# Fewer, larger operations in a local-attention stage, and new step orders for four segments of a software pipeline

**Profiler page.** How to read it: one execution, slowest core, us unless ns; L and a number is a source line. 1 busy time by engine, 2 the same in 40 slices (tenths; PEclk the granted TensorE clock), 3 DMA queues, 4 the chain that set the end, 5 groups by cost and what they waited for, 6 DMA issues and landing times.

```text
span 2491.8 us, 50055 instructions
## 1 busy us (share of the span) xinstructions
PE 1848.2 (74%) x19185; PEld 1124.4 (45%) x19185; DVE 1608.1 (65%) x2723; ACT 1385.3 (56%) x1959; POOL 747.4 (30%) x884
## 2 busy tenths in 40 slices
PE   4637676978788786978788787969688776686555
PEld 3324333644445454545445454535454444343434
DVE  5446557587675967587676857597767853663433
ACT  3516455656566655667465665667475644464332
POOL 1100014143331425142333315142333323333341
PEclk8968778989899898989899898989899887788878
DMA  4000000000000000000000000000000000000000
GB/s 119 1 4 2 1 5 1 2 1 2 11 1 2 1 11 2 2 1 2 10 2 1 1 11 2 2 1 2 10 2 1 2 5 1 1 1 5 1 1 5
DMA packets 20875, 14.77 MB, mean 6 GB/s; under 512 B 6819, under 2 KB 19469, under 8 KB 20621
## 3 DMA queue, kind: packets, MB, share of 16 engines
q1 hardware_dynamic: 20621, 11.32, 1.6%
HBM read 9.21 MB, written 2.10 MB: 5 GB/s over the span
## 4 chain that ended last, share of the span: by engine, by line
PE 45%; DVE 18%; issue 16%; ACT 9%; DVEq 6%; POOLq 3%; ACTq 3%; POOL 1%; DMA 0%; SPq 0%
PE ring L1103 10%; PE ring L1180 6%; DVE neg_max L923 4%; PE ring L1311 4%; ACT fbig L615 4%; PE ring L1165 3%; PE ring L1314 3%; PE ring L1388 3%; PE ring L1154 3%; DVEq L1014 2%; PE ring L1368 2%; PE ring L1269 2%; DVE bbig L1016 2%; PE ring L1352 2%; ACT bbig L615 2%
## 5 line engine op out<-in xcount | busy, mean ns | idle before, releaser
L615 ACT ACTIVATE fbig<-ring 128x1024 f32<-128x1024 f32 (+2 forms) x640 | 687.6, 1118 | 167.1 <-PE ring L1103 66.2
L923 DVE TENSOR_REDUCE neg_max<-ring 128x2 f32<-128x1024 f32 x512 | 609.3, 1218 | 172.0 <-PE ring L1144 114.6
L615 ACT ACTIVATE bbig<-ring 128x1024 f32<-128x1024 f32 x192 | 189.6, 1022 | 211.5 <-PE ring L1103 135.2
L569 POOL TENSOR_TENSOR lrn<-lss,neg_half 128x16 f32<-128x16 f32 x64 | 190.4, 2974 | 380.5 <-DVE lss L1007 365.5
L1154 PE MATMUL ring<-fbig 59*128 59x512 bf16 (+1 forms) x1024 | 210.8, 426 | 79.3 <-ACT fbig L615 57.6
L1180 PE MATMUL ring<-fbig,v_all 128*32 128x256 f32 x4096 | 258.0, 394 | 13.4 <-ACT fbig L615 6.7
L1103 PE MATMUL ring<-ident,bbig 128*128 128x128 f32 x585 | 120.4, 370 | 177.4 <-DVE bbig L1016 157.6
L1165 PE MATMUL ring<-fbig 59*128 59x512 bf16 (+1 forms) x1024 | 203.0, 408 | 59.5 <-ACT lprob L615 32.1
L573 POOL TENSOR_TENSOR bbig<-bbig,rot_s 128x256 f32<-128x256 f32 x256 | 220.4, 891 | 0.0
L615 ACT ACTIVATE lprob<-ring,lneg 128x128 f32<-128x128 f32 x512 | 139.0, 383 | 144.3 <-DVE lneg L1027 130.7
L497 POOL TENSOR_TENSOR rstd<-mv,neg_half 128x4 f32<-128x4 f32 x48 | 48.9, 1019 | 476.2 <-DVE mv L826 476.2
(11 more groups left out here) (163 smaller groups left out, 3479.2 us busy)
## 6 DMA issues: line engine op xcount, KB each, us to landing
x_next<-in_x SPq DMA_DIRECT2D x8, 256.0 KB, 3.3
out<-yb SPq DMA_DIRECT2D x8, 256.0 KB, 2.8
wl_qkv<-in_wl_qkv SPq DMA_DIRECT2D x1, 1536.0 KB
w<-in_w SPq DMA_DIRECT2D x1, 682.0 KB
rot_c<-in_rot_c SPq DMA_DIRECT2D x2, 256.0 KB
rot_s<-in_rot_s SPq DMA_DIRECT2D x2, 256.0 KB
wl_o<-in_wl_o SPq DMA_DIRECT2D x2, 256.0 KB
fbig<-in_alibi_b SPq DMA_DIRECT2D x1, 256.0 KB, 6.1
```

Of the source, the lines that this page charges most:

```text
L569: G.tensor_tensor(lrn[:, t, :], lss[:, t, :], neg_half[:, 0:16], ALU.pow).then_inc(lrn_ready, 1)
L615: return nc.scalar.activation(dst, src, func, **k)
L923: release(V.tensor_reduce(neg_max[:, g, t, 2 * pr:2 * pr + 2], take(a, "s1", *i)[:].rearrange("p (m s) -> p m s", m=2), op=ALU.max, axis=A ...
```

**Starting point.**

- time, median of 3: 2495.57 us (2494.83 to 2498.28)
- the profiled execution's own time: 2493.65 us
- span of the profiled execution: 2491.8 us
- TensorE (PE) matmul busy: 1848.2 us, 74%
- VectorE (DVE) busy: 1608.1 us, 65%, 2723 instructions
- ScalarE (ACT) busy: 1385.3 us, 56%
- GpSimd (POOL) busy: 747.4 us, 30%
- granted TensorE clock, mean: 0.87

**Reference program.**

```python
def rotary_xpos(q, k):
    ...
    q = q * cos * scale + rotate_half(q) * sin * scale
    k = k * cos / scale + rotate_half(k) * sin / scale
    return (q, k)
def local_attention(q, k, v):          # 8 heads of 64, windows of 64
    ...
    attn = jax.nn.softmax(sim, axis=-1)
    out = jnp.einsum('bhwij,bhwjd->bhwid', attn, bv)
...
x = _layernorm(x + _L0_attn_ref(x, ...), axis=-1)
x = _layernorm(x + _L0_ffn_ref(x, ...), axis=-1)
x = _layernorm(x + _L1_attn_ref(x, ...), axis=-1)
x = _layernorm(x + _L1_ffn_ref(x, ...), axis=-1)   # two local layers, l2norm(q), l2norm(k)
```

**Patch.** Four strings of digits and three groups of operations. The orders of FIRST and the lists of steps stay. SECOND and NEXT get strings of their own; ORDER and LAST_ORDER get other digits. In the "qk" step VectorE's two multiplications with the cosines become one over both sides (q and k), and GpSimd's four with the sines become two; in LAST one of these two is done by VectorE. In the "pv" step VectorE's two reciprocals become one and its two multiplications become one, each reading both banks of the PSUM buffer.

```diff
-ORDER = ("0002000220000000020002020000203020000200200003000232020030003002000030000000003002300030003000300003"
-         "0000433000300030000404000400444014000400212200000001200011200200101102032000201020320320100000002003"
-         "000330200003020033000310003010034003300000300130000000401400040001041000044004004404")
-LAST_ORDER = ("2222222222323323233232333334333344444444222222232222332233233233233433334444444444")
+ORDER = ("0002000220000000200020002000200032002000200033200230000020003032000000030000000200300030000300003000"
+         "0030430300030030000404004000444014001042010211201000002002000001200102030020000201203200000030023022"
+         "000300010330023003000300103000131004003000300010000030013004004000000041404044004404")
+SECOND_ORDER = ("0000000000000000000000000000000000000000000000000000000000000000000000000000000000000000000000100000"
+         "1000000001000110101000000000000010000000001000000000001000000000000000000000000010000100100010010010"
+         "00")
+NEXT_ORDER = ("2020022002223220220003322033203320333030034033003000340444444040020022000002000022023222320322333020"
+         "300020300003033000000304030300000300000300000000040000040000040000404440444")
+LAST_ORDER = ("2222222322232322333322333333334333344444444222222232223232233233233233333433334444444444")
...
-        SECOND = Segment(interleaved([ATT[0] + ATT[1], FFN] + NO_BACK, ORDER), FIRST.after(1))
+        SECOND = Segment(interleaved([ATT[0] + ATT[1], FFN], SECOND_ORDER), FIRST.after(1))
         BOTH = Segment(interleaved([ATT[0] + ATT[1], FFN] + BACK, ORDER), SECOND.after(1))
-        NEXT = Segment(interleaved([absent(ATT[0]) + ATT[1], absent(FFN)] + BACK, ORDER), BOTH.after(seqs - 2))
+        NEXT = Segment(interleaved([ATT[1], []] + BACK, NEXT_ORDER), BOTH.after(seqs - 2))
         LAST = Segment(interleaved([[], []] + BACK, LAST_ORDER), NEXT.after(1))
...
                     G.tensor_tensor(lrn[:, t, :], lss[:, t, :], neg_half[:, 0:16], ALU.pow).then_inc(lrn_ready, 1)
-                    for half in range(2):
-                        for side in range(2):
-                            G.tensor_tensor(
-                                lsq[:, t % 2, side, :, 32 * half:32 * half + 32],
-                                lqk[:, t % 2, side, :, 32 - 32 * half:64 - 32 * half],
-                                rot_s[:, l, t, side, 32 * half:32 * half + 32].unsqueeze(1).broadcast_to([P, LH, 32]),
-                                ALU.mult)
+                    for half in range(1 if seg is LAST else 0, 2):
+                        to, of = slice(32 * half, 32 * half + 32), slice(32 - 32 * half, 64 - 32 * half)
+                        G.tensor_tensor(lsq[:, t % 2, :, :, to], lqk[:, t % 2, :, :, of],
+                                        rot_s[:, l, t, :, to].unsqueeze(2).broadcast_to([P, 2, LH, 32]), ALU.mult)
                     pool.drain().then_inc(lsin_ready, 1)
...
-                        for side in range(2):
-                            V.tensor_tensor(lrs[:, t % 2, side], lqk[:, t % 2, side],
-                                            rot_c[:, l, t, side, :].unsqueeze(1).broadcast_to([P, LH, LD]), ALU.mult)
+                        V.tensor_tensor(lrs[:, t % 2], lqk[:, t % 2], rot_c[:, l, t].unsqueeze(2).broadcast_to([P, 2, LH, LD]), ALU.mult)
                         dve.drain()
                         V.tensor_scalar(lss[:, t, :], lss[:, t, :], 1e-24, None, ALU.max).then_inc(lss_ready, 1)
+                        if seg is LAST:
+                            dve.drain()
+                            to, of = slice(0, 32), slice(32, 64)
+                            V.tensor_tensor(lsq[:, t % 2, :, :, to], lqk[:, t % 2, :, :, of],
+                                            rot_s[:, l, t, :, to].unsqueeze(2).broadcast_to([P, 2, LH, 32]), ALU.mult)
+                            dve.drain()
...
-                        for m in range(2):
-                            o4 = o[:, 512 * m:512 * m + 4 * (LD + 1)].rearrange("p (h d) -> p h d", d=LD + 1)
-                            V.reciprocal(lrsum[:, 4 * m:4 * m + 4], o4[:, :, LD])
+                        o4 = o[:].rearrange("p (m c) -> p m c", m=2)[:, :, 0:4 * (LD + 1)].rearrange("p m (h d) -> p m h d", d=LD + 1)
+                        inverse = lrsum[:].rearrange("p (m h) -> p m h", m=2)
+                        V.reciprocal(inverse, o4[:, :, :, LD])
                         dve.drain()
-                        for m in range(2):
-                            o4 = o[:, 512 * m:512 * m + 4 * (LD + 1)].rearrange("p (h d) -> p h d", d=LD + 1)
-                            last = V.tensor_tensor(lo[:, 4 * m:4 * m + 4], o4[:, :, 0:LD],
-                                                   lrsum[:, 4 * m:4 * m + 4].unsqueeze(2).broadcast_to([P, 4, LD]), ALU.mult)
+                        last = V.tensor_tensor(lo[:].rearrange("p (m h) d -> p m h d", m=2), o4[:, :, :, 0:LD],
+                                               inverse.unsqueeze(3).broadcast_to([P, 2, 4, LD]), ALU.mult)
                         release(last, *L, "pv", t)
```

More of the change, by code:

```diff
@@ L59 @@
          "11111111111111")
-ORDER = ("0002000220000000020002020000203020000200200003000232020030003002000030000000003002300030003000300003"
-         "0000433000300030000404000400444014000400212200000001200011200200101102032000201020320320100000002003"
-         "000330200003020033000310003010034003300000300130000000401400040001041000044004004404")
-LAST_ORDER = ("2222222222323323233232333334333344444444222222232222332233233233333433334444444444")
+ORDER = ("0002000220000000200020002000200032002000200033200230000020003032000000030000000200300030000300003000"
[6 more added lines that the diff above has]
+         "300020300003033000000304030300000300000300000000040000040000040000404440444")
+LAST_ORDER = ("2222222322232322333322333334333344444444222222232223232233233233333433334444444444")
 LOCAL_FRONT = [("qk", 0), ("qk", 1), ("ro", 0), ("rT", 0), ("v", 0), ("qk", 2), ("ro", 1), ("rT", 1), ("qk", 3), ("ro", 2), ("rT", 2),
@@ L125, in interleaved @@
     assert len(order) == sum(len(s) for s in streams)
-    return [(step[0], step[2]) for step in order if step is not None]
-def absent(steps):
-    return [None] * len(steps)
+    return [(step[0], step[2]) for step in order]
 class Segment:
@@ L210, in build @@
         BACK = [head_steps(), local_steps(), foot_steps()]
-        NO_BACK = [absent(s) for s in BACK]
         WEIGHTS = weight_steps()
         FIRST = Segment(interleaved([ATT[0], FFN, [], [], [], WEIGHTS], FIRST_ORDER), [1] + [0] * (RING - 1) + [1])
-        SECOND = Segment(interleaved([ATT[0] + ATT[1], FFN] + NO_BACK, ORDER), FIRST.after(1))
+        SECOND = Segment(interleaved([ATT[0] + ATT[1], FFN], SECOND_ORDER), FIRST.after(1))
         BOTH = Segment(interleaved([ATT[0] + ATT[1], FFN] + BACK, ORDER), SECOND.after(1))
-        NEXT = Segment(interleaved([absent(ATT[0]) + ATT[1], absent(FFN)] + BACK, ORDER), BOTH.after(seqs - 2))
+        NEXT = Segment(interleaved([ATT[1], []] + BACK, NEXT_ORDER), BOTH.after(seqs - 2))
         LAST = Segment(interleaved([[], []] + BACK, LAST_ORDER), NEXT.after(1))
@@ L220, in build @@
         assert place(("l", 0, "xT")) < place((1, "xT")) and place((0, "norm")) < place((1, "xT")) < place(("f", "q1", 0))
+        place = SECOND.order.index
+        assert place((0, "norm")) < place((1, "xT")) < place(("f", "q1", 0))
+        place = NEXT.order.index
+        assert place(("l", 0, "xT")) < place((1, "xT"))
         ident = sb("ident", [P, P])
```

**Forecast.** Waits between engines in the common step order were taken to bound the full turn, one tile's rotation chain LAST. Savings of 12 + 8 + 15 + 6 = 41 us gave 2455 us, range 2415 to 2488.

**Outcome.** New time over old: 1.0233, so slower.

The change makes the kernel slower: 2553.19 us (2550.86 to 2556.03, 4 runs) against 2495.2 us, a ratio of 1.0233 with a 95% interval of 1.0215 to 1.0251. The forecast was 2455 us, 2415 to 2488.

The account below looks back on a forecast made before the run.

Parts of the forecast that it names:

- for the full turn, whose digits move little, I estimate 1 us more per turn: Six full turns, new step order: a further saving of 1 us per turn, 6 us in all.
- The way to the other side: Full turn: TensorE step behind a later result costs 7 to 10 us per turn, ending 2500 to 2515; slower: 0.06.
- Joined operations save about 0.43 us of VectorE per tile, 12 us in all: VectorE's joined cosines, "pv" products, reciprocals: 0.43 us per tile, 3.4 per full turn; perhaps 12 us with new orders.
- 5 us for certain: Certain part of the joined-operations saving, from VectorE holding 18% of the chain that ended last.
- LAST: 8 us forecast: LAST: half the sines move to VectorE beside GpSimd's power, about 1.5 us less per tile over 8 tiles; 8 us taken.
- SECOND, NEXT: 15 us forecast: New orders in SECOND (199 us) and NEXT with LAST (some 470 us): 2 to 3% saved, 15 us.

**Why the prediction was wrong.**

**The main cause is the new order of the full turn, worth 54 to 59 us.** The median with everything new was 2553.2 us; with the old full-turn string alone put back it was 2499.1, from ten times that spread from 2493.4 to 2514.6, so that this difference is known to some 15 us. With separate operations, where the times spread less, the new string makes 2531.7 us out of 2472.9. The rest adds up by the medians: new strings for SECOND, NEXT and LAST alone, the segments around the six full turns, -21 us (2494.1 to 2472.9), joined operations on top of these +26 us (to 2499.1), new full-turn string +54 us (to 2553.2).

**The step that failed is "for the full turn, whose digits move little, I estimate 1 us more per turn".** It named a saving of 6 us. The profile gave no ground for either size or sign: it showed that waits in the common order set the turn, and a string that differs at 106 of its 284 digits was read as one that moves little. The turn grew by 13.5 us, of which the new string alone makes 9.4 to 9.5 (276.5 to 285.9 us with separate operations, 280.6 to 290.1 with joined ones). The way to the other side, a step of TensorE behind a later result for 7 to 10 us a turn, was named rightly and of the right size. Its end at 2500 to 2515 us counted on the other savings, and being slower at all got a chance of 0.06.

How digits cost time can be read where the lag starts, in a block of 31 digits near the middle of the turn. There the new string puts the feed-forward's last rounding ahead of the layer's last add, and its transpose and three gate steps ahead of and between the second attention's transposes. TensorE (start, us, engine, line, and in brackets idle time and what ended it), first before, then after; the loads that mark the turn are at 913.91 and 929.62 us:

```profile
1071.57 0.66 PE L1103 MATMUL ring<-ident,yb 128*128 128x128 f32 x4 [0.78 <-DVE yb L1069]
1074.40 5.40 PE L1311 MATMUL ring<-wl_qkv,xTb 128*128 128x512 f32 x8 [2.17 <-ACTq L718]
1079.64 3.74 PE L1103 MATMUL ring<-identb,aug 128*128 128x128 bf16 x64
1083.88 0.39 PE L1154 MATMUL ring<-fbig 51*128 51x512 bf16 x2 [0.51 <-ACT fbig L615]
```

```profile
1090.74 0.66 PE L1106 MATMUL ring<-ident,yb 128*128 128x128 f32 x4 [2.34 <-DVE yb L1072]
1092.93 3.78 PE L1314 MATMUL ring<-wl_qkv,xTb 128*128 128x512 f32 x4 [0.91 <-ACTq L719]
1096.51 3.54 PE L1272 MATMUL ring<-wguT,fbuf 128*128 128x352 f32 x8
1099.89 1.88 PE L1314 MATMUL ring<-wl_qkv,xTb 128*128 128x512 f32 x4
1108.38 0.60 PE L1157 MATMUL ring<-fbig 51*128 51x512 bf16 x4 [1.45 <-DVE fbuf L967]
```

The rounding on VectorE now lies between the layer's last matmul and its last add. TensorE's transposes of the sum `yb` wait 2.34 us for that add instead of 0.78. Before, the eight projections of the local layer's first two tiles run in one piece. After, eight gate matmuls stand between them, and the second tile's start 170.3 us behind the load instead of about 163. VectorE, before and then after:

```profile
1070.83 0.69 DVE L1069 TENSOR_TENSOR yb<-ring,yb 128x512 f32<-128x512 f32 x1 [0.98 <-PE ring L1395]
1081.84 1.22 DVE L1002 TENSOR_REDUCE lss<-bbig 128x16 f32<-128x1024 f32 x1 [0.31 <-ACTq L730]
1084.45 1.22 DVE L923 TENSOR_REDUCE neg_max<-ring 128x2 f32<-128x1024 f32 x1
```

```profile
1090.00 0.68 DVE L1072 TENSOR_TENSOR yb<-ring,yb 128x512 f32<-128x512 f32 x1
1098.76 1.22 DVE L1003 TENSOR_REDUCE lss<-bbig 128x16 f32<-128x1024 f32 x1 [2.90 <-ACTq L731]
1103.81 1.22 DVE L1003 TENSOR_REDUCE lss<-bbig 128x16 f32<-128x1024 f32 x1 [1.47 <-ACTq L731]
1108.81 2.36 DVE L924 TENSOR_REDUCE neg_max<-ring 128x2 f32<-128x1024 f32 x2 [0.49 <-PE ring L1157]
```

The add comes 160.4 us behind the load instead of 156.9. VectorE idles 2.9 and 1.5 us for what ScalarE makes of these tiles' projections; before, the rounding filled the first of these waits. The second attention's run of maxima, 1.2 us each, begins 179.2 us behind the load instead of 170.5 (1108.81 - 929.62 and 1084.45 - 913.91). With these 31 digits put back in the kernel after, the time fell by 31 us, to 2522.1; with the 117 digits behind them put back instead, by 37 us, to 2516.5. The two do not simply add up, as the whole string is worth 54 us. With the 31 digits alone made new, the kernel before became 19 us slower (2512.9 us). So the loss sits in at least two places; the second, and the digits ahead of the block, were not taken further apart.

**"Joined operations save about 0.43 us of VectorE per tile, 12 us in all" failed in size and in sign: they cost 26 us, or 22 beside the new full-turn string.** By the medians of kernels with the old full-turn string and the other three new, VectorE's joined operations with LAST's moved product make 18 of the 26 us (2472.9 to 2491.3), the joined sines 8 (to 2499.1). Three things were wrong.

First, the size. Durations of two instructions in a row overlap, and their means cannot simply be added. The timeline has them in pairs. Before:

```profile
985.92 1.28 DVE L1004 TENSOR_TENSOR bbig<-bbig,rot_c 128x512 f32<-128x512 f32 x2
1001.07 0.25 DVE L1032 RECIPROCAL lrsum<-ring 128x4 f32<-128x4 f32 x2 [0.42 <-PE ring L1352]
1001.40 0.76 DVE L1036 TENSOR_TENSOR lo<-ring,lrsum 128x256 f32<-128x256 f32 x2
```

Joined, in the kernel with only the old full-turn string put back:

```profile
943.60 1.21 DVE L1004 TENSOR_TENSOR bbig<-bbig,rot_c 128x1024 f32<-128x1024 f32 x1
1003.12 0.21 DVE L1037 RECIPROCAL lrsum<-ring 128x8 f32<-128x8 f32 x1 [0.42 <-PE ring L1355]
1003.40 0.69 DVE L1039 TENSOR_TENSOR lo<-ring,lrsum 128x512 f32<-128x512 f32 x1
```

That is 0.07 + 0.04 + 0.07 = 0.18 us per tile, not 0.43, and 1.4 us in a turn, not 3.4. The "5 us for certain" were taken from VectorE's 18% of the chain that ended last; such a share is no floor, since the chain changes with the change.

Second, GpSimd's joined sines were not priced in the full turn. VectorE's products with two SBUF inputs and GpSimd's products do not run at the same time, and the one that starts later waits for the other to end. The same tile in turn 3, VectorE and then GpSimd. Before:

```profile
955.43 1.21 DVE L1013 TENSOR_TENSOR bbig<-bbig 128x1024 f32<-128x1024 f32 x1
956.72 1.58 DVE L1016 TENSOR_TENSOR bbig<-bbig,lrn 128x1024 f32<-128x1024 f32 x1
955.59 4.66 POOL L573 TENSOR_TENSOR bbig<-bbig,rot_s 128x256 f32<-128x256 f32 x4
```

With all operations joined and the old full-turn string:

```profile
954.05 2.03 DVE L1018 TENSOR_TENSOR bbig<-bbig 128x1024 f32<-128x1024 f32 x1
956.15 2.12 DVE L1021 TENSOR_TENSOR bbig<-bbig,lrn 128x1024 f32<-128x1024 f32 x1
953.75 3.45 POOL L577 TENSOR_TENSOR bbig<-bbig,rot_s 128x512 f32<-128x512 f32 x2
```

An undisturbed joined sine product takes 1.24 us (a pair 2.48), a separate one 0.69 (four 2.76). Undisturbed, the joined one that began at 953.75 ends at 954.99; the add was issued at 954.05 and ends at 956.08, 1.09 us behind it. The second sine product then has to wait, ends at 957.20, and the norm product ends 1.07 us later. Undisturbed, each of VectorE's two takes 1.22 us. So VectorE loses 0.8 and 0.9 us to it, where it lost 0.4 before. TensorE's transposes wait for exactly this product, here over the whole kernel before and after:

```profile
L1103 PE MATMUL ring<-ident,bbig 128*128 128x128 f32 x585 | 120.4, 370 | 177.4 <-DVE bbig L1016 157.6
L1106 PE MATMUL ring<-ident,bbig 128*128 128x128 f32 x585 | 117.1, 362 | 202.9 <-DVE bbig L1021 162.8
```

With the sines joined alone, the kernel before goes from 2494.1 to 2514.5 us. The product with the norms then takes 1480 ns in the mean:

```profile
L1013 DVE TENSOR_TENSOR bbig<-bbig,lrn 128x1024 f32<-128x1024 f32 x64 | 94.7, 1480 | 4.8
```

That is 116 ns more a tile, and the add takes 78 ns more (1307), together 1.6 us in a turn of eight such tiles. The turn grew by 3.3 us, so these longer instructions are at most half of it directly. TensorE's transposes waited 167.1 us for the product, where they waited 157.6. The Trainium skill, "SBUF — State Buffer", section "Who interferes with whom", says that a VectorE instruction with two SBUF inputs contends with a GpSimd instruction that reads SBUF, and that the first to issue decides who blocks. By that rule a longer GpSimd instruction is a longer block, and these rows agree. GpSimd's power of 16 elements reads SBUF too, yet a pair of VectorE products with two SBUF inputs took 1.28 us beside it, as without it; there the measurement decides.

Third, VectorE's own joining, which only saves work, costs 13 us when done alone (2507.1 against 2494.1). Its loads show that the turn changes its length within one run:

```profile
637.14 0.39 SPq L457 DMA_DIRECT2D x_next<-in_x  x1
913.87 0.39 SPq L457 DMA_DIRECT2D x_next<-in_x  x1
1193.33 0.38 SPq L457 DMA_DIRECT2D x_next<-in_x  x1
1473.20 0.38 SPq L457 DMA_DIRECT2D x_next<-in_x  x1
1753.08 0.38 SPq L457 DMA_DIRECT2D x_next<-in_x  x1
```

The distances are 276.7, 279.5, 279.9 and 279.9 us. The same piece of the turn, from 139.7 us behind the load, in the second turn and in the fourth (window and length, busy us of the five engines, granted clock, DMA share, GB/s), and the output projection in it:

```profile
776.80:783.30 6.50, 4.07 (x23) 2.73 (x23) 4.52 (x17) 2.66 (x3) 3.36 (x6) 1.00 0.00 0
1333.00:1339.50 6.50, 4.07 (x20) 3.23 (x19) 4.23 (x16) 1.71 (x3) 2.89 (x5) 0.74 0.01 3
```

```profile
779.44 1.16 PE L1247 MATMUL ring<-woT,xT 128*128 128x128 f32 x8 [0.69 <-ACT xT L615]
1335.40 2.08 PE L1247 MATMUL ring<-woT,xT 128*128 128x128 f32 x8 [0.69 <-ACT xT L615]
```

The granted clock is at 2.4 GHz in the second turn and at 1.2 GHz for part of this piece in the fourth, so the same eight matmuls take 0.9 us more. In both turns TensorE had come to them through two short waits, 0.78 and 0.69 us. By its end the turn is 3.1 us behind. That the clock fell there is shown: the stretch has a granted clock of 0.74 in the third to the sixth turn, and of 1.00 in the second to the sixth of the kernel before. That the fall is what holds the turn at 279.9 us was not tested by an experiment that changes the clock alone. It is not needed for a turn of that length: with only the sines joined, and with only the 31 digits new, the turns also take 279.9 us and this stretch stays at 1.00. So the cause of the 13 us, and of most of the 18 us above, stays open.

**LAST: 8 us forecast, 1 us lost.** The GpSimd part of a tile became 1.3 us shorter, as said. What failed is that this part bounds LAST. GpSimd already idled 61.8 us in LAST ahead of its powers, for VectorE's clamped squares `lss`, and with the shorter sines it idled 66.7. The new order alone brought LAST from 219.9 to 217.6 us; with the operations it is 221.1. The sine product that moved to VectorE takes 0.69 us when alone and 0.96 in the mean, GpSimd's 1.69 instead of 1.24: they wait for each other. But LAST also took 221.0 us with VectorE's joining alone and all sines still on GpSimd, so the moved product is not needed for the loss. What takes up the saving was not found.

**SECOND, NEXT: 15 us forecast.** Right, and a little small: the two became 7.4 and 10.8 us shorter. With LAST's new order they save 21 us in a kernel where nothing else was changed, which at 2472.9 us is the fastest of all that were run.

**Why the whole missed.** The forecast added four savings: joined operations 12, LAST 8, SECOND and NEXT 15, full turn 6. Only the third is there. A term that is repeated six times was given the smallest sum and hardly any range, though nothing in the rows bore it.

**What to carry to other kernels.**

In an in-order pipeline a new step order can be the largest and least known term of a change: give it a range of its own, times the number of turns, and time it apart from all else, segment by segment. Before joining operations on GpSimd, look at what VectorE does with two SBUF inputs at that time: a longer instruction there holds VectorE longer. Price a joined pair by what the pair takes in the timeline, and do not take a small saving in a periodic kernel as given at the end.

**What the runs showed of the hardware.**

- Turns lay at a few lengths, 3.4 us or a multiple of it apart: 276.5 us in the kernel before and in the one with new strings around the full turns only; 279.9 with the sines joined, with VectorE's operations joined and with the 31 new digits, three quite different edits of the kernel before; 283.3 with the late digits put back; 283.2 once and then 286.7 to 286.9 with the new strings and separate operations; 290.1 with everything new. Two kernels did not settle: the one with the 31 old digits in the kernel after (286.7, 285.6, 284.7, 283.3 us between stores), and the one with only the old full-turn string put back, whose last turn took 282.8 us behind three of 279.9, and whose times fall into two groups. So a saving or loss below such a step may show as nothing or as a whole step. What sets the step was not tested.
- GpSimd's power of 16 elements is on record for 2.9 us but does not hold VectorE: in the kernel before it ran from 946.78 to 949.69 us, and the pair of cosine products, with two SBUF inputs each, took 1.28 us from 947.72 on, as a pair did without it from 945.11 on. Its sine products did hold even a VectorE instruction of 16 elements, 1.07 us instead of 0.17 (the clamp of the squared norms at 1106.82 us of the kernel after).
